# The last batch's second half moves into the first lane of the last woven stage

## The edit

There are four stages where there were five. In the last one the first lane runs the first half of batch 3 and then its second half, while the second lane runs the second half of batch 2. A new string, END, orders that stage; WEAVE, for the other two woven stages, is another string of the same length. For batch 3 the second half takes lane 0's tiles, banks 0 to 4 and the 3 slots of `ring1`. Of the filler matmuls in the second half, only those in chunks of END's closing run of `f` (14 chunks, from `f6` on) stay.

```diff
-WEAVE = ("ssfsfsffsfsffssfffsfsssfffsffffsfsfsfsfsfsffsfsfsfsfsffsssfsfssfsfffffssfsfssfsfsfssfsfssfsfssffsfsf"
...
+WEAVE = ("sfsfssffsfffsffffsssssfffsffffsfsfssfsfsfsffsfsfsfsfsssfsfsfssffsfffffssfsfsfsfsfsffsfsfsffsfsfsfffs"
...
+END = ("ffffsfffsffsfssfsffffsfffsfsffsfffsfsffsfsfffsfsffsfffsfsffffsfsffsfsffffsffssfffsfffsfffffffffffsss"
+       "fffffffsfsfffffffsffffffffffffffsffffffffffffffsffsfffffffffffsffsfsfsfsffffsfsfsfsffffffffffsfsfsff"
+       "ssfsffsssssfssfssffssffffsfsfsffffffffffsffsffsssffffsffsffsffsffsffssfffffsfsfffffsffsfsfssfffsfsff"
+       "fsfsfsfsfffffsffsffsffffffffffffff")
...
-    names = (iter(FIRST), iter(SECOND))
-    weave = "f" * len(FIRST) if stage == 0 else "s" * len(SECOND) if stage == NB else WEAVE
+    names = (iter(FIRST + SECOND if stage == NB - 1 else FIRST), iter(SECOND))
+    weave = "f" * len(FIRST) if stage == 0 else END if stage == NB - 1 else WEAVE
...
+ALONE = set(SECOND[-(len(END) - len(END.rstrip("f"))):])
...
-    for stage in range(NB + 1):
-        run = [first(stage) if stage < NB else iter(()), second(stage - 1) if stage else iter(())]
+    for stage in range(NB):
+        run = [chain(first(stage), second(stage)) if stage == NB - 1 else first(stage), second(stage - 1) if stage else iter(())]
...
+def lane_of(b):
+    return 0 if b == NB - 1 else 1
...
         def W2(b, i, at, n, k):
+            if lane_of(b) == 0:
+                return W1(NB, i, at, n, k)
...
+        space = (Space(one, ONE, 0), Space(two_, TWO, 3 * NT * NH * 19 - NT * (NH * 19 - D)))
...
-                alone = b == NB - 1
-                banks = cycle(range(8)) if alone else cycle((5, 6, 7))
+                h_ = lane_of(b)
+                banks = cycle((5, 6, 7) if h_ else range(5))
...
+                def fillers(chunk, n):
+                    return n if chunk in alone else 0
...
-                normed_T(b, 4, 1, 0, banks, 18 * idle)
+                normed_T(b, 4, h_, normed, banks)
...
-                transposed(b, "QT4", lambda t, h: ym[1][:, t, h * P:(h + 1) * P], banks, 90 * idle)
+                transposed(b, "QT4", lambda t, h: ym[h_][:, t, h * P:(h + 1) * P], banks)
...
-                normed_T(b, 7, 1, 6, banks, 46 * idle)
+                normed_T(b, 7, h_, normed + 6, banks, fillers("xt7", 46))
...
+            def load_piece2(b, i):
+
+                if lane_of(b) == 0:
+                    n = len(PIECES1) * NB + i
+                    if i < len(PIECES2):
+                        load_second(i, ring1[:, n % NSLOT1, :], chunk1_loaded[n % NSLOT1])
```

More of the change, by code:

```diff
@@ L1 @@
 from contextlib import ExitStack
-from itertools import cycle
+from itertools import chain, cycle
 import concourse.bass as bass
@@ L145 @@
+END = ("ffffsfffsffsfssfsffffsfffsfsffsfffsfsffsfsfffsfsffsfffsfsffffsfsffsfsffffsffssfffsfffsfffffffffffsss"
+       "fffffffsfsfffffffsffffffffffffffsffffffffffffffsffsfffffffffffsffsfsfsfsffffsfsfsfsffffffffffsfsfsff"
+       "ssfsffsssssfssfssffssffffsfsfsffffffffffsffsffsssffffsffsffsffsffsffssfffffsfsfffffsffsfsfssfffsfsff"
+       "fsfsfsfsfffffsffsffsffffffffffffff")
 assert WEAVE.count("f") == len(FIRST) and WEAVE.count("s") == len(SECOND)
+assert END.count("f") == len(FIRST) + len(SECOND) and END.count("s") == len(SECOND)
@@ L159, in interleaved, with before @@
         coming = [next(r, None) for r in run]
-        for half, name in order_of(stage):
-            if coming[half] == name:
-                coming[half] = next(run[half], None)
+        for lane, name in order_of(stage):
+            if coming[lane] == name:
+                coming[lane] = next(run[lane], None)
         assert coming == [None, None], coming
-NORMS = (4, 7)
+def lane_of(b):
+    return 0 if b == NB - 1 else 1
+NORMS, TANHS = (4, 7), (4, 10)
+def before(b, each, other):
+    return each * b if lane_of(b) else other * NB
@@ L364, in network @@
[L364 to L386, removed]
+        class Space:
+            def __init__(self, t, size, begin):
+                ar = Area(t, size)
+                ar.take(begin)
+                self.qsT = v3(ar.take(2 * S), 2)
+                self.y4 = v3(ar.take(NT * D), NT)
+                self.yT4 = v3(ar.take(2 * S), 2)
+                ar = Area(t, size)
+                self.sg5 = v3(ar.take(2 * S), 2)
+                self.hid5 = ar.take(4 * S).rearrange("p (e f n) -> p e f n", e=2, f=2)
+                self.xg = v3(ar.take(NTILE * D), NTILE)
+                self.xgT = ar.take(2 * 2 * P).rearrange("p (a k n) -> p a k n", a=2, k=2)
+                self.sgt = v3(ar.take(2 * 2 * P), 2)
+                self.hidt = v3(ar.take(2 * 2 * P), 2)
+                self.yt = v3(ar.take(3 * D), 3)
+                self.yg = t[:, 3072:3072 + 2 * NT * D].rearrange("p (c t d) -> p c t d", c=2, t=NT)
+                ar = Area(t, size)
+                K6, V6 = [None, None], [None, None]
+                K6[0] = v3(ar.take(2 * S), 2)
+                self.att = v3(ar.take(NT * D), NT)
+                self.n1 = v3(ar.take(NT * D), NT)
+                V6[0] = v3(ar.take(NT * D), NT)
+                K6[1] = v3(ar.take(2 * S), 2)
+                V6[1] = v3(ar.take(NT * D), NT)
+                self.K6, self.V6 = K6, V6
+                self.Q6 = v3(ar.take(2 * S), 2)
+                self.P6 = v3(ar.take(NT * S), NT)
+                self.PT6 = v3(ar.take(2 * S), 2)
+                self.n2 = self.att
+                self.attT = K6[0]
+                self.h6 = self.Q6
+                self.v6 = v3(V6[0].rearrange("p t d -> p (t d)"), 2)
+                self.sg7 = v3(t[:, 3072:3072 + 2 * S], 2)
+                self.hid7 = v3(t[:, 4096:4096 + 6 * S], 6)
@@ L483, in wait_piece2 @@
         def wait_piece2(eng, b, i):
+            if lane_of(b) == 0:
+                wait_piece1(eng, NB, i)
+                return
             n = len(PIECES2) * b + i
@@ L527, in normed_T @@
                 for t in range(NT):
-                    pe.wait_ge(xn_ready[half], NT * (NORMS[half] * b + n) + t + 1)
+                    pe.wait_ge(xn_ready[half], NT * n + t + 1)
                     for h in range(2):
@@ L568, in chan_major, with router @@
                 full(mm(o, lambda k: w[:, k, c:c + P], lambda k: act_T[:, k, :], range(2)), key)
-            def router(b, s, half, at):
+            def router(b, s, half, weights, at):
                 key = (b, f"RT{s}")
                 o = room(key, at)
-                w = row("l1r" if half == 0 else "l2r").rearrange("p (k n) -> p k n", k=2)
+                w = row(weights).rearrange("p (k n) -> p k n", k=2)
                 for t in range(NT):
@@ L723, in first @@
                 yield "xt0"
-                normed_T(b, 0, 0, 0, banks)
+                normed_T(b, 0, 0, NORMS[0] * b + 0, banks)
                 yield f"f{NG - 1}"
@@ L826, in first @@
                 yield "xt2"
-                normed_T(b, 2, 0, 2, banks, 58 * idle)
+                normed_T(b, 2, 0, NORMS[0] * b + 2, banks, 58 * idle)
                 yield "s1"
@@ L856, in first @@
                 yield "xt3"
-                normed_T(b, 3, 0, 3, banks, 18 * idle)
+                normed_T(b, 3, 0, NORMS[0] * b + 3, banks, 18 * idle)
                 yield "r3"
                 both_taken(b, "xT3")
-                router(b, 3, 0, next(banks))
+                router(b, 3, 0, "l1r", next(banks))
                 def expert(e, at, n, k):
@@ L906, in second @@
             def second(b):
-                alone = b == NB - 1
-                banks = cycle(range(8)) if alone else cycle((5, 6, 7))
+                h_ = lane_of(b)
+                banks = cycle((5, 6, 7) if h_ else range(5))
                 ctxT = ctxT_[:, b % 2, :, :]
-                idle = int(alone)
+                tiles = space[h_]
+                normed = before(b, NORMS[1], NORMS[0])
+                alone = ALONE if h_ == 0 else ()
+                def fillers(chunk, n):
+                    return n if chunk in alone else 0
                 yield "xt4"
-                normed_T(b, 4, 1, 0, banks, 18 * idle)
+                normed_T(b, 4, h_, normed, banks)
                 yield "qp"
@@ L917, in second @@
                 for i in range(2):
-                    token_major((b, "q4", i), next(banks), i, xnT[1], W2(b, 0, 0, 512, 2))
+                    token_major((b, "q4", i), next(banks), i, xnT[h_], W2(b, 0, 0, 512, 2))
                 yield "qt"
-                pe.wait_ge(sparse_ready[1], b + 1)
-                transposed(b, "QT4", lambda t, h: ym[1][:, t, h * P:(h + 1) * P], banks, 90 * idle)
+                pe.wait_ge(sparse_ready[h_], before(b, 1, 1) + 1)
+                transposed(b, "QT4", lambda t, h: ym[h_][:, t, h * P:(h + 1) * P], banks)
                 yield "y"
@@ L933, in second @@
                     in_sbuf(pe, (b, "y4", t))
-                transposed(b, "yT4", lambda t, h: y4[:, t, h * P:(h + 1) * P], banks)
+                transposed(b, "yT4", lambda t, h: tiles.y4[:, t, h * P:(h + 1) * P], banks)
                 yield "o4"
```

(110 more changed lines are left out.)

236 lines of the change are left out of this document (111 added, 125 removed).

## The program it belongs to

```python
for b in range(4):
    # first half: L0 attention (16 heads, window 128 + 16 global tokens), L0 dense feed-forward with
    # a router of 50 coordinate-descent iterations, L1 banded attention, L1 mixture of 4 experts + conv
    # second half:
    x = x + focused_linear_attention(layernorm(x), ctx) # L2: top-11 of 16 channels kept per head
    h = layernorm(x)
    x = x + shared_ffn(h) + top2_of_8_experts(h)         # L2: silu gate, up, down
    x = x + relu(decoder_block(layernorm(x), ctx))       # L3: two softmax attentions over 512 keys, FFN
    x = x + silu_ffn(layernorm(x), wint / 127)           # L3: 768 hidden
```

## The kernel as it stood

| what | value |
|---|---|
| median of 3 executions | 1824.56 us (1824.32 to 1830.58) |
| profiled execution | 1829.84 us, span of the trace 1828.1 us |
| TensorE (PE) busy | 1603.3 us, 88% of the span |
| VectorE (DVE) busy | 1098.8 us, 60% |
| ScalarE (ACT) / GpSimd (POOL) busy | 519.7 us, 28% / 205.3 us, 11% |
| mean granted TensorE clock | 0.929 of full speed |
| the chain that ended last | PE 67%, DVE 18%, issue 5%, DMA 3%, POOL 3%, ACT 3% |

### Profiler output for the unedited kernel

The page is one execution under the profiler, slowest core; times in us unless marked ns, Lnnn a source line. Parts: engine busy times, 40 slices in busy tenths (PEclk is TensorE's granted clock), DMA queues, the critical chain, the costliest instruction groups (busy, mean ns, idle before and its releaser), DMA issues.

```text
span 1828.1 us, 25735 instructions
## 1 busy us (share of the span) xinstructions
PE 1603.3 (88%) x8588; PEld 1060.0 (58%) x8588; DVE 1098.8 (60%) x4708; ACT 519.7 (28%) x1143; POOL 205.3 (11%) x335
## 2 busy tenths in 40 slices
PE   7988987899998898899998897989999794859778
PEld 3555554577666564567666564557666562547444
DVE  4765678655567767655657768555657875222343
ACT  2325113233352213234352212223262211012220
POOL 2010110201200101110300101010300100011000
PEclk9999998789998998889999898789999897879899
DMA  7000110256111021056210111056300000058000
GB/s 310 2 24 18 49 58 24 74 174 195 67 53 35 26 86 35 32 190 212 76 52 17 44 64 58 1 176 204 117 18 36 29 1 29 1 183 275 32 18 12
DMA packets 41890, 142.05 MB, mean 78 GB/s; under 512 B 4768, under 2 KB 20128, under 8 KB 39328
## 3 DMA queue, kind: packets, MB, share of 16 engines
q1 hardware_dynamic: 38688, 132.01, 21.5%
q0 software_dynamic: 3072, 8.39, 1.4%
HBM read 124.26 MB, written 16.12 MB: 77 GB/s over the span
## 4 chain that ended last, share of the span: by engine, by line
PE 67%; DVE 18%; issue 5%; DMA 3%; POOL 3%; ACT 3%; SPq 0%; DVEq 0%; POOLq 0%; ACTq 0%
PE ps L515 38%; PE ps L669 3%; PE ps L521 3%; PE ps L603 3%; PE ps L618 3%; PE ps L692 2%; DVE two L1808 2%; DVE small L1694 2%; PE ps L807 2%; PE ps L652 1%; PE ps L530 1%; PE ps L879 1%; PE ps L546 1%; POOL slots_in L1386 1%; DVE two L1800 1%
## 5 line engine op out<-in xcount | busy, mean ns | idle before, releaser
L515 PE MATMUL ps<-xnT,ring 128*128 128x512 f32 x576 | 265.9, 615 | 2.3 <-DVE xnT L1688 1.0
L515 PEld LDWEIGHTS ps<-xnT,ring 128*128 128x128 f32 x576 | 111.6, 198 | 134.9 <-issue 132.4
L1481 ACT ACTIVATE one<-ps,small 128x288 f32<-128x288 f32 (+2 forms) x256 | 104.9, 459 | 251.5 <-DVE small L1867 248.5
L515 PE MATMUL ps<-ring,two 128*128 128x256 f32 x688 | 172.6, 393 | 3.8 <-issue 2.2
L515 PE MATMUL ps<-two,ring 128*128 128x128 f32 (+1 forms) x1024 | 159.3, 311 | 10.5 <-ACT two L1414 5.4
L515 PEld LDWEIGHTS ps<-two,ring 128*128 128x128 f32 x1024 | 131.7, 202 | 32.0 <-issue 29.8
L515 PEld LDWEIGHTS ps<-ring,two 128*128 128x128 f32 x688 | 129.3, 197 | 28.4 <-issue 10.9
L1414 ACT ACTIVATE two<-ps 128x256 f32<-128x256 f32 (+1 forms) x184 | 80.1, 457 | 204.0 <-PE ps L546 74.8
L1867 DVE CUSTOM_DVE_ANT_0 ps<-ps,constb 128x288 f32<-128x288 f32 (+2 forms) x256 | 99.6, 431 | 33.8 <-PE ps L603 19.9
L1892 DVE COPY one<-ps 128x512 f32<-128x512 f32 (+1 forms) x144 | 85.9, 597 | 48.2 <-PE ps L618 44.0
L1288 POOL TENSOR_SCALAR small<-small 128x4 f32<-128x4 f32 x44 | 12.6, 286 | 890.8 <-DVE small L1697 890.8
(11 more groups left out here) (307 smaller groups left out, 2766.7 us busy)
## 6 DMA issues: line engine op xcount, KB each, us to landing
ring<-in_experts SPq DMA_DIRECT2D x60, 768.0 KB, 4.6
ring<-in_first SPq DMA_DIRECT2D x16, 1024.0 KB, 4.8
ring<-in_second SPq DMA_DIRECT2D x16, 768.0 KB, 4.7
ring<-in_first SPq DMA_DIRECT2D x12, 768.0 KB, 4.2
ring<-in_wint SPq DMA_DIRECT2D x12, 768.0 KB, 4.3
two<-slots_in SPq DMA_DIRECT2D x12, 640.0 KB, 5.9
slots_out<-two SPq DMA_DIRECT2D x60, 128.0 KB, 4.5
ring<-in_second SPq DMA_DIRECT2D x8, 512.0 KB
```

The costliest lines, as they stand in the source:

```text
L515: ins = T.matmul(out_, lhs(k), rhs(k), start=start and k == ks[0], stop=stop and k == ks[-1])
L1481: taken(A(probs[:, slot_of(u), j, 0:WIN[qt]], psb((b, "S", u, j))[:, 0:WIN[qt]], ACT.Exp, bias=nm[:, u % 2, j:j + 1], scale=-1.0), (b, "S" ...
```

## Measured

Run time went down by 4.5%.

The changed kernel takes 1743.86 us (median; 1740.69 to 1749.07) against 1824.44 us before in the same runs. The ratio is 0.9547, with a 95% interval of 0.9521 to 0.9573: 4.5% or about 81 us faster.

The account below looks back on a forecast made before the run. TensorE was taken to bound the woven stages and a dependent chain the last; the last two, 713 us, would merge into about 630 us (574 us plus 55 us closing), a gain of about 82 us: 1742 us, range 1708 to 1782 us.

Parts of the forecast that it names:

- the sum: Last stage after the change: 522 us of TensorE work at 91% needs 574 us; with closing chunks, together about 630 us.
- The stage at the end: Last of the five old stages: one batch's dependent chain bounds it; TensorE busy 223 of 308 us, 35 us of that fillers.
- The merged stage: Batch 3's whole chain with batch 2's second half: 620 to 640 us, a gain of about 82 us.
- the woven stages' 91%: TensorE's busy share in the last old stage that interleaves two lanes: 369 of 405 us.
- the two stages that it replaces: Last two stages of the kernel before: 405 + 308 = 713 us.
- The closing 14 chunks alone: End of the last stage: some 35 us of TensorE work running alone for about 55 us, an estimate.
- It leaves some 240 us of gaps for 188 us of work: Batch 3's chain, about 608 us by itself, leaves TensorE gaps that batch 2's second half fills, giving a like stage time.
- The fillers were taken as part of the stage's chain: Old stage at the end: 35 us of TensorE's 223 busy us are filler matmuls, the only work the change removes.
- The narrower lane: Slower case: strict order, three weight slots, five banks, so no gaps filled; last stage 761 us, kernel 1872 us; slower chance 0.03.
- The new order of the other two woven stages: The two interleaved stages ahead of the last: neutral within 10 us each, since they stand at 91% already.

## Review

### Why the prediction was right

The forecast was 1742 us, and 1743.86 us was measured. The main cause of the gain is the order of the last stage, which lays batch 2's second half into the waits of batch 3's chain: putting that order in took the kernel from 1824.13 us, with the moved half in its new lane but nothing overlapped with it, to 1750.26 us, with the order of the other stages as before in both (36 fillers, 8.1 us of TensorE time partly spent inside waits, went out in the same step). That the sum came out so close is partly luck: it took two lengths too short by the same 19 us. One step of the reasoning was too loose.

- **The stage at the end is bound by a chain, with about 188 us of work: right.** Of its 312.7 us, TensorE was busy 227.1 us, 39.5 us of them with fillers, which leaves about 188 us.
- **The merged stage takes 620 to 640 us, by work at the woven stages' 91%: a little short.** It took 649 us, 19 us more than the 630 us of the sum. The work was taken as 557 us, because the stage borders were rounded; it is 570 us by the trace, and with the 10 us of fillers that remain the engine is busy 89% of the stage. For the same reason the two stages that it replaces were taken as 713 us, where the trace has 732.2 us, again 19 us more. The difference, 83 us, therefore came out as forecast. The closing 14 chunks alone were put at 55 us and took 54.5 us (from 1684.4 us).
- **"It leaves some 240 us of gaps for 188 us of work": the step that was too loose.** The gaps were fewer: in the kernel before, the first half of batch 0 alone (259.6 us) and the stage at the end (312.7 us) hold 376 us of TensorE work without the fillers, which leaves 196 us. And gaps and work of the right size do not fill each other by themselves. Every engine takes its instructions in the written order, so a chunk that stands a little too early makes the other lane wait, and one that stands too late leaves the gap open. With the same chunks spread evenly over the same chain the kernel took 1832.28 us against 1827.28 us before, no gain at all: TensorE was idle for 127.2 us in the last stage, where the changed kernel's order left 68.9 us and the two stages of the kernel before 125.0 us. The same matmuls also took 32.7 us more of busy time, at a granted clock of 0.87 instead of 0.93. The forecast came true because the order was good, and nothing in the profile of before could show that. On the written order, the Trainium skill says in "PSUM — Partial Sum Buffer", section "Engine vs sequencer instructions", that the queues of ScalarE, VectorE and GpSimd are strictly first in, first out, and that matmuls start and complete in program order. The runs agree: with batch 2's chunks written behind batch 3's focus step instead of inside it, TensorE sat idle for 25.8 us, in a stretch in which the changed kernel ran them.
- **One wait, taken apart, bears this out.** With batch 2's chunks moved out of batch 3's focus step to the place behind it, TensorE sat idle there for 25.8 us, and the kernel took 1773.61 us, 30 us more than the changed kernel. Of the 36.0 us between the two traces, 22.7 us belong to that place; most of the rest arose in an earlier stretch, whose order is the same, at a lower clock (0.85 against 0.91).
- **The fillers were taken as part of the stage's chain: right in the sum, not seen as a cost of their own.** In the kernel before, 90 of them stood behind a semaphore wait, so they started only when the awaited data were there and held the path for 21.3 us. Without them alone the kernel took 1809.13 us against 1827.28 us. The Trainium skill, "TensorE: Matmul & The Clock Gate", section "Loop structure matters more than you think", warns that a long wait for DMA between matmuls makes TensorE go cold, so that the next matmul runs cold. The trace agrees, here for a wait for VectorE: after 25.5 us of idle time eight transposes took 1.97 us at 1.2 GHz, and 1.04 us at 2.4 GHz behind the fillers. Paying 21.3 us for a faster clock brought back some 3 us: from the transposes to the end the kernel before took 255.6 us, and 258.2 us without the 90 fillers.
- **The narrower lane was named only as a danger: it does cost.** With the moved half behind everything else in the lane of three weight slots and five banks, the kernel took 1824.13 us, 15.0 us more than in its old lane without those 90 fillers. TensorE waited 12.0 us for experts' weights instead of 1.1 us; slots and banks were not tested apart. With the other lane's chunks between the expert tiles this wait is 1.0 us in the changed kernel's order, and 6.5 us in the even one.
- **The new order of the other two woven stages is neutral within 10 us each: right, on the good side.** They ended 6 us earlier than in the kernel before (1090.0 and 1095.9 us), and four traces with the old order and three with the new one put the gain at 1 to 9 us. With that order alone put back the kernel took 1750.26 us, and its interval overlaps that of the changed kernel.

In sum, between medians taken partly in different runs: 18 us less from the fillers, 15 us more from the lane while nothing overlaps with it, 74 us less from the order of the last stage, 6 us less from that of the others.

### What to carry to other kernels

Idle time in a dependent chain is worth something only to work that stands, in every engine's list, inside the wait itself: before counting on a gap, read from the timeline which wait opens it and how long it lasts, and put independent work of that length between the instruction that starts the wait and the one that ends it. Look on which side of its wait instruction a group of filler matmuls stands: behind it they delay the very work that they are to speed up, here by 21.3 us. What the 90 would do ahead of the wait was not tried. A resource that binds when a phase runs alone (weight slots here) may not bind when other work stretches that phase.

### What the runs showed of the hardware

The granted clock differed between two kernels in a stretch with the same order of instructions. TensorE ran the same 1698 matmuls in the same order, from the start of the last stage to the query projections of batch 3's focus step, in 312.3 us at a mean of 0.91 in the changed kernel, and in 325.0 us at 0.85 in the kernel with the focus chunks moved; in two windows of 20 us from 1200 us on it was 0.50 (1.2 GHz throughout) and 0.67, against 0.77 and 0.97. In a third kernel, the one with only the other stages' order put back, the same stretch took 315.3 us at 0.88. Why they differ is open. Differences of some 10 us between such traces should therefore be placed in the timeline before they are put down to an edit.
